# Seven block products instead of eight in a gated feed-forward network on eight cores

### What is the reference?

```python
def reference(x, W, bias, w1, s1, w2, s2, h1, sh1, h2, sh2, w3, s3):   # x: 8 x 2048 x 1024, float32
    ln = lambda t: (t - mean(t)) / sqrt(var(t) + 1e-5)                 # over the last axis
    h = einsum('bsh,oh->bso', ln(x), W) + bias
    x = x + cumsum(h, axis=-1)                                         # W: 1024 x 1024
    t = ln(x)
    h = silu((t @ w1.T) * s1) * ((t @ w2.T) * s2)                      # w1, w2: 4096 x 1024, ternary
    h = gelu((h @ h1.T) * sh1)                                         # h1: 4096 x 4096, exact gelu
    h = gelu((h @ h2.T) * sh2)                                         # h2: 4096 x 4096
    return x + (h @ w3.T) * s3                                         # w3: 1024 x 4096
```

### What was edited?

All feed-forward products are computed by Strassen's scheme with seven products (Winograd's form). Weights and activations are split in 2 x 2 blocks: output features in halves, input features in halves, tokens in halves of 512. A step is now a pair of output tiles (j and its partner in the other half), with seven products into PSUM banks of 512 columns. VectorE forms the sums of weight blocks and of activation blocks (bf16) and adds up products (float32); ScalarE copies out the products that two results share. The activation buffers are full, so the residual x goes to DRAM after the front and comes back before w3. The weights are re-laid on the host, so that each partition reads one long run. In the gate stage there are two buffers of one step each; for h1, h2 and w3 five slots of half the former size.

```diff
+LAYERS = ("h1", "h2", "w3")
+PAIRS = {"h1": 16, "h2": 16, "w3": 4}
+ORDER_FIRST = ("P1", "P2", "P7", "P5", "P6", "P4", "P3")
+ORDER = ("P1", "P7", "P5", "P6", "P2", "P4", "P3")
+GATE_ORDER = ("A1", "G1", "A2", "G2", "A6", "G6", "A5", "G5", "A7", "G7", "A4", "G4", "A3", "G3")
+RHS = {"P1": "B11", "P2": "B21", "P3": "B22", "P4": "T4", "P5": "T1", "P6": "T2", "P7": "T3"}
...
 # sync queue
+                for i in range(ND):
+                    e.wait_ge(v_xadd, ND * c + i + 1)
+                    e.dma_start(out=x1d[c, i * P:(i + 1) * P, :], in_=x_t(i)).then_inc(s_x1s[i], 16)
+                e.wait_ge(s_pe, G[("h2", c, NJ - 1, "P3")])
+                for i in (0, 4, 1, 5, 2, 6, 3, 7):
+                    e.wait_ge(s_x1s[i], 16 * (c + 1))
+                    e.dma_start(out=x_t(i), in_=x1d[c, i * P:(i + 1) * P, :]).then_inc(s_x1l[i], 16)
...
 # gpsimd queue
+            def load_gate(c, j):
+                if j >= 2:
+                    e.wait_ge(s_pe, G[("w12", c, j - 2, "G3")])
+                    e.wait_ge(v_s12, 4 * (NJ * c + j - 1))
+                elif j == 1:
+                    e.wait_ge(s_pe, G[("SS2", c, 0)])
+                elif c > 0:
+                    e.wait_ge(s_pe, G[("w3", c - 1, 3, "P4")])
+                e.dma_start(out=g_raw(j), in_=w12r[j]).then_inc(s_w12[j % 2], 16)
...
 # tensor, gate stage: 14 products of 4 matmuls; "A" is w1, "G" is w2
+            def gate(c, j):
+                for p in GATE_ORDER:
...
+                    elif n == "3":
+                        e.wait_ge(v_add, NADD[("w12", c, j, p[0] + "22")])
...
+                    for k in range(4):
...
+                        m = e.matmul(bank(GB[p]), g_lhs(j, p, k), xin(x, k),
+                                     start=(k == 0 and n in "125"), stop=(k == 3),
+                                     skip_group_check=n in "6743")
+                    m.then_inc(s_pe)
...
 # tensor, h1, h2, w3: 7 products of 16 matmuls
+            def layer_pair(layer, c, j):
+                for p in order_of(j):
...
+                    elif p == "P4":
+                        raw_landed(e, layer, c, j, "d")
+                        e.wait_ge(v_add, NADD[(layer, c, j, "r")])
...
+                    for k in range(16):
+                        if j == 0:
+                            inputs_ready(layer, c, x, k)
+                        m = e.matmul(pbank(layer, j, p), lhs[:, k * P:(k + 1) * P], row(IN[layer][x], k),
+                                     start=(k == 0 and p in ("P1", "P5", "P6", "P7")),
+                                     stop=(k == 15), skip_group_check=p in ("P2", "P3", "P4"))
+                    m.then_inc(s_pe)
...
 # vector
+            def gate_sums(c, j):
+                n = 4 * (NJ * c + j)
+                e.wait_ge(s_w12[j % 2], 16 * (8 * c + j // 2 + 1))
...
+                a, s = g_raw(j), g_sum(j)
+                e.tensor_tensor(g_block(s, 0), g_block(a, 2), g_block(a, 3), ALU.add).then_inc(v_s12)
+                e.tensor_tensor(g_block(s, 2), g_block(a, 0), g_block(a, 2), ALU.subtract).then_inc(v_s12)
+                e.wait_ge(v_s12, n + 1)
+                e.tensor_tensor(g_block(s, 1), g_block(s, 0), g_block(a, 0), ALU.subtract).then_inc(v_s12)
+                e.wait_ge(v_s12, n + 3)
+                e.tensor_tensor(g_block(s, 3), g_block(a, 1), g_block(s, 1), ALU.subtract).then_inc(v_s12)
...
+            def hidden_sums(c, k):
+                i = IN["h1"]
...
+                e.tensor_tensor(row(i["T3"], k), row(i["B22"], k), row(i["B12"], k), ALU.subtract).then_inc(v_t)
...
+                e.tensor_tensor(row(i["T4"], k), row(i["B21"], k), row(i["T2"], k), ALU.subtract).then_inc(v_t)
...
+            def gate(c, j):
...
+                add("A11", "A2", "A1")
+                add("G11", "G2", "G1")
+                gated("11", bank(GB["G2"]))
+                if j + 1 < NJ:
+                    gate_sums(c, j + 1)
+                if j >= 1:
+                    hidden_sums(c, j - 1)
+                add22("A")
+                add22("G")
+                gated("22", bank(GB["G2"]))
+                gated("21", bank(GB["G4"]))
+                add("A12", "A3", "A6")
+                add("G12", "G3", "G6")
+                gated("12", bank(GB["G3"]))
...
+            def layer_pair(layer, c, j):
...
+                if j == 0:
+                    if layer == "h1":
+                        hidden_sums(c, NJ - 1)
+                    else:
+                        for g in range(TG):
+                            between(layer, c, "T3", g)
+                        for g in range(TG):
+                            between(layer, c, "T1", g)
...
+                        for g in range(TG):
+                            between(layer, c, "T2", g)
+                    sum2(layer, c, j)
+                    if layer != "h1":
+                        for g in range(TG):
+                            between(layer, c, "T4", g)
...
+                e.tensor_tensor(q, q, pbank(layer, j, "P6"), ALU.add).then_inc(v_add)
...
+                e.tensor_tensor(r, q, pbank(layer, j, "P7"), ALU.add).then_inc(v_add)
...
+                e.tensor_tensor(pbank(layer, j, "P6"), r, pbank(layer, j, "P5"), ALU.add).then_inc(v_add)
+                sum4(layer, c, j)
```

More of the change, by code:

```diff
@@ L15 @@
 C = 1024
+TH = 512
 NCH = 2
@@ new lines, in numbered, with front_groups, pe_names @@
+def numbered(names):
+    return {name: n + 1 for n, name in enumerate(names)}
+def front_groups(c):
+    names = [("S1", c, 0), ("SS1", c, 0), ("H", c, 0)]
+    for o in range(1, ND):
+        names += [("H", c, o), ("Y", c, o - 1)]
+    return names + [("Y", c, ND - 1), ("S2", c, 0), ("SS2", c, 0)]
+def pe_names():
+    for c in range(NCH):
+        yield from front_groups(c)
+        for j in range(NJ):
+            for p in GATE_ORDER:
+                yield ("w12", c, j, p)
+        for layer in LAYERS:
+            for j in range(PAIRS[layer]):
+                for p in order_of(j):
+                    yield (layer, c, j, p)
@@ new lines, in s_names, with add_names @@
+def s_names():
+    for c in range(NCH):
+        todo = [(layer, c, j) for layer in LAYERS for j in range(PAIRS[layer])]
+        yield (*todo[0], "S1")
+        yield (*todo[0], "S3")
+        for n, pair in enumerate(todo):
+            yield (*pair, "S2")
+            yield (*pair, "S4")
+            if n + 1 < len(todo):
+                yield (*todo[n + 1], "S1")
+                yield (*todo[n + 1], "S3")
+def add_names():
+    for c in range(NCH):
+        for j in range(NJ):
+            for n in ("A11", "G11", "A22", "G22", "A12", "G12"):
+                yield ("w12", c, j, n)
+        for layer in LAYERS:
+            for j in range(PAIRS[layer]):
+                for n in ("q", "r", "c22", "c21", "c12"):
+                    yield (layer, c, j, n)
@@ new lines, in copy_names, with act_names @@
+def copy_names():
+    for c in range(NCH):
+        for j in range(NJ):
+            for n in ("A1", "G1", "A6", "G6", "A7", "G7"):
+                yield ("w12", c, j, n)
+        for layer in LAYERS:
+            for j in range(PAIRS[layer]):
+                yield (layer, c, j, "P1")
+def act_names():
+    for c in range(NCH):
+        for j in range(NJ):
+            for n in ("11", "22", "21", "12"):
+                yield ("w12", c, j, n)
+        for layer in ("h1", "h2"):
+            for j in range(NJ):
+                for n in (("11", "22", "21", "12") if j == 0 else ("22", "11", "21", "12")):
+                    yield (layer, c, j, n)
@@ new lines, in out_names, with gate_names, t_names @@
+def out_names():
+    for c in range(NCH):
+        for j in range(4):
+            for n in (("11", "22", "21", "12") if j == 0 else ("22", "11", "21", "12")):
+                yield ("w3", c, j, n)
+def gate_names():
+    for c in range(NCH):
+        for j in range(NJ):
+            for n in ("11", "22", "21", "12"):
+                yield (c, j, n)
+TG = 8
+def t_names():
+    for c in range(NCH):
+        for n in ("T3", "T1", "T2", "T4"):
+            yield ("w12", c, 0, n)
+        for j in range(NJ):
+            for n in ("T3", "T1", "T2", "T4"):
+                yield ("h1", c, j, n)
+        for layer in ("h2", "w3"):
+            for n in ("T3", "T1", "T2", "T4"):
+                for g in range(TG):
+                    yield (layer, c, g, n)
@@ new lines, in slot_plan @@
+def slot_plan():
+    at = {"c": 0, "a": 1, "d": 2, "b": 3}
+    spare, prev, uses, plan = 4, None, [0] * 5, {}
+    for c in range(NCH):
+        for kind in ("w",) + LAYERS:
+            for j in range(1 if kind == "w" else PAIRS[kind]):
+                if prev is None:
+                    take = dict(at)
+                else:
+                    take = {"c": spare, "a": at["c"], "d": at["a"], "b": at["b"]}
+                    spare = at["d"]
+                freed = {"c": ("d", before(prev)), "a": ("c", prev), "d": ("a", prev), "b": ("b", prev)}
+                for m in "cadb":
```

(285 more changed lines are left out.)

558 lines of the change are left out of this document (313 added, 245 removed).

### What did one profiled run look like?

The page is one execution under the profiler, slowest core; times in us unless marked ns, Lnnn a source line. Parts: engine busy times, 40 slices in busy tenths (PEclk is TensorE's granted clock), DMA queues, the critical chain, the costliest instruction groups (busy, mean ns, idle before and its releaser), DMA issues.

```text
span 2622.0 us, 26015 instructions; the slowest of 8 cores (2612.1 to 2622.0 us)
## 1 busy us (share of the span) xinstructions
PE 2551.8 (97%) x11708; PEld 1147.7 (44%) x11708; DVE 214.9 (8%) x242; ACT 287.6 (11%) x262; POOL 273.1 (10%) x184
## 2 busy tenths in 40 slices
PE   5899998999999999999998999999999999999999
PEld 2344443444444444444433444444444444444444
DVE  4411100000000000000153111000000000000000
ACT  3211110000000000000032111000000000000000
POOL 0000110111111111111100001111111111111110
PEclk9899999999999999999998999999999999999999
DMA  8165698888888888789942447988888888888873
GB/s 146 17 90 71 68 83 75 80 73 75 79 79 73 75 79 79 73 75 112 153 89 43 69 70 74 98 75 74 77 80 74 75 77 80 74 75 78 80 96 65
DMA packets 635724, 208.39 MB, mean 79 GB/s; under 512 B 594400, under 2 KB 631264, under 8 KB 635616
## 3 DMA queue, kind: packets, MB, share of 16 engines
q0 software_dynamic: 629568, 188.76, 73.9%
q1 hardware_dynamic: 4608, 16.78, 2.0%
q10 hardware_dynamic: 1440, 1.19, 0.2%
HBM read 387.06 MB, written 8.39 MB: 151 GB/s over the span
## 4 chain that ended last, share of the span: by engine, by line
PE 94%; DMA 3%; DVE 2%; ACT 1%; issue 0%; ACTq 0%; DVEq 0%; POOLq 0%
PE ps L242 94%; DMA wb<-h1T 2%; DMA bias_sb<-biasc 1%; DVE u_sb L399 1%; DVE v_sb L465 0%; ACTq L494 0%; DVE stat L425 0%; DVE stat L389 0%; ACT v_sb L516 0%; ACT stat L533 0%; DVE v_sb L395 0%; DVE x_sb L431 0%; ACT stat L506 0%; ACT stat L508 0%; DVE stat L414 0%
## 5 line engine op out<-in xcount | busy, mean ns | idle before, releaser
L242 PE MATMUL ps<-v_sb,wb 128*128 128x512 bf16 x6144 | 1334.8, 380 | 16.5 <-DVE v_sb L465 16.3
L242 PE MATMUL ps<-u_sb,wb 128*128 128x512 bf16 x5376 | 1170.1, 380 | 8.1 <-DMA wb<-h1T 8.0
L242 PEld LDWEIGHTS ps<-v_sb,wb 128*128 128x128 bf16 x6144 | 601.7, 98 | 749.3 <-issue 29.3
L242 PEld LDWEIGHTS ps<-u_sb,wb 128*128 128x128 bf16 x5376 | 526.1, 98 | 649.1 <-issue 21.2
L206 POOL DMA_DIRECT2D wb<-h1T x64 | 107.2, 1676 | 788.0 <-PE ps L242 768.4
L206 POOL DMA_DIRECT2D wb<-h2T x64 | 107.2, 1676 | 776.8 <-PE ps L242 776.8
L479 DVE SCALAR_TENSOR_TENSOR x_sb<-ps,s_sb,x_sb 128x1024 f32<-128x1024 f32 x16 | 20.5, 1282 | 1905.6 <-PE ps L242 1905.6
L555 ACT ACTIVATE u_sb<-ps,sh_sb 128x1024 bf16<-128x1024 f32 x64 | 71.3, 1114 | 812.7 <-PE ps L242 812.7
L550 ACT ACTIVATE v_sb<-ps,sh_sb 128x1024 bf16<-128x1024 f32 x64 | 71.3, 1114 | 795.9 <-PE ps L242 795.9
L473 DVE SCALAR_TENSOR_TENSOR u_sb<-ps,s_sb,v_sb 128x1024 bf16<-128x1024 f32 x64 | 82.2, 1284 | 358.5 <-PE ps L242 358.5
L543 ACT ACTIVATE v_sb<-ps,s_sb 128x1024 bf16<-128x1024 f32 x64 | 71.3, 1114 | 357.6 <-PE ps L242 357.6
(11 more groups left out here) (33 smaller groups left out, 103.7 us busy)
## 6 DMA issues: line engine op xcount, KB each, us to landing
wb<-h1T POOLq DMA_DIRECT2D x64, 1024.0 KB, 13.1
wb<-h2T POOLq DMA_DIRECT2D x64, 1024.0 KB, 12.6
wb<-w1T POOLq DMA_DIRECT2D x16, 1024.0 KB, 8.9
wb<-w2T POOLq DMA_DIRECT2D x16, 1024.0 KB, 13.2
wb<-w3T POOLq DMA_DIRECT2D x16, 1024.0 KB, 10.7
x_sb<-xT SPq DMA_DIRECT2D x16, 512.0 KB, 7.7
outT<-x_sb SPq DMA_DIRECT2D x16, 512.0 KB, 3.0
wb<-wT POOLq DMA_DIRECT2D x4, 1024.0 KB, 20.0
```

Source lines behind the costliest of these rows:

```text
L242: return e.matmul(psum_h(name, h), lhs, rhs, start=first, stop=last)
```

### How long did it take before?

| | before |
|---|---|
| time, median of 3 runs | 2634.12 us (2629.79 to 2636.23) |
| profiled execution, its time / span of slowest core | 2623.74 / 2622.0 us |
| TensorE busy, matmuls | 2551.8 us (97%), 11708 |
| VectorE / ScalarE busy | 214.9 us (8%) / 287.6 us (11%) |
| weight queue, share of the 16 engines' span | 73.9% (188.76 MB in 629568 packets) |
| chain that ended last | TensorE 94%, DMA 3%, VectorE 2%, ScalarE 1% |

### What was predicted before the run?

TensorE was taken to bound the kernel: 2634 - 304 (matmuls removed) + 95 (gate stage) + 36 (starts of h2 and w3) + 20 (chunk turn, sums after fronts) = 2481 us; predicted 2480 us, range 2430 to 2550.

### Did it help?

Run time went up by 1.6%.

The changed kernel takes 2677.32 us (median of 4 runs, 2671.15 to 2728.98) against 2635.18 us before: ratio 1.0159, 95% interval 1.0128 to 1.019. It is slower by 1.6%, where 5.9% faster was forecast. In some executions one die ran slower at a lower granted clock (0.94 instead of 0.96 for the changed kernel); ratios and intervals leave these out, the medians and ranges still contain them, so an experiment's lowest time is given too. The profiled execution took 2671.15 us, span 2669.5 us.

The account below looks back on a forecast made before the run.

Parts of the forecast that it names:

- Seven products save 304 us: Feed-forward, 11264 matmuls at 215.6 ns on TensorE: seven products for eight remove 1408 matmuls, worth 304 us.
- No stall in h1, h2 and w3: Steps of h1, h2, w3: 112 matmuls take 24.1 us against about 9 us on VectorE; loads have room, no stall.
- The gate loop: Gate stage: load, weight sums, activation sums, add, A3 and G3 chain to 14.7 to 15.6 us against 12.1; 85 to 110 us lost.
- an earlier load would not help much: Gate stage: VectorE alone needs some 11 us a step, so an early load would not free it much.
- The starts of h2 and w3: First steps of h2 and w3: activation sums ahead of P6 and P4 lose about 9 us, four times, 36 us.
- The turn between chunks and the sums after each front, 20 us: Between chunks, residual stores precede the next x load; with activation sums after each front, this adds some 20 us.
- The way to a slower kernel that the forecast named: Gate stage: a 14.7 us load makes steps 21.4 us, gives back 298 us, about 2684 us in all; slower had chance 0.04.

### Why was the prediction wrong?

The forecast was 2480 us, from 304 us saved and some 150 us given back; measured were 2677 us. The main cause: the change added two waits of TensorE on VectorE's sums, one inside every step of h1, h2 and w3 and one inside every gate step, which together gave back nearly all that the matmuls saved: 72 x 1.84 = 132 us in h1, h2 and w3, and some 160 us in the gate stage (28 steps of 17.8 us on average instead of 12.1), part of that through a lower clock after the gaps, against 304 us. The start, the fronts and the first steps of the stages did the rest. With product P5 moved ahead of P7 and the gate load released one pair of products earlier, so that the first wait was gone in all but 6 steps and the second cut from 100 to 40 us, the same seven-product kernel took 2443 us, 0.9277 of the time before (0.9258 to 0.9296).

- **Seven products save 304 us: right.** 1408 fewer matmuls at 215.6 ns. With P5 moved ahead of P7, a step of h1 ran at 24.17 us, its 112 matmuls at that rate to 0.1%.
- **No stall in h1, h2 and w3: this step failed.** The forecast compared sums of work, 9 us of VectorE in a step of 24. But the weights of product P6 are written in place over those of P5, P5 ran directly ahead of P6, and so the 1.23 us of that sum and the signals around it lay bare between two products: 1.84 us in each of 72 steps, whatever VectorE's load. The order of the products was in the diff, and so was the in-place sum. Putting P7 between them took the kernel from 1.0159 to 0.9709 of the time before, 119 us, with nothing else touched.
- **The gate loop: right in kind, too small.** The chain of load, sums, add and the last two products was forecast at 14.7 to 15.6 us, and 85 to 110 us lost; the steps took 16 to 20 us and the stage lost 173 us more than before. Load (8.4 us) and sums (4.3 us) were sized well. The term that was mis-sized is the last: the products A3 and G3 took 2.9 us on average and up to 3.5 instead of 1.7. TensorE had stood still for 3.6 us on average just before, and in the step that was read closely the granted clock of these 8 matmuls was 0.50, 1.2 GHz instead of 2.4. About 1 us more went to the gaps between release, issue and the first sum. The forecast also held that an earlier load would not help much, because VectorE alone needs some 11 us a step; releasing the load one product pair earlier gave 109 us back. Leaving the load alone and moving the weight sums behind the adds that A3 and G3 wait for gave about as much or more, 2549.89 us in one run, so neither the load's length nor the amount of VectorE's work held the steps at 16 to 20 us.
- **The starts of h2 and w3: near.** 36 us were forecast for the activation sums that stand ahead of P6 and P4 in a first step; these four steps took 30.6 to 32.4 us, together 30 us over 24.15 each, 7 of them the wait that every step has.
- **The turn between chunks and the sums after each front, 20 us: near.** The second front lost 10 us more than before; the sums after the fronts are inside the gate stage's 173, where the first step of each chunk took 24 us. The forecast had no term for the start: the first matmul came 15 us later, as below.
- **The way to a slower kernel that the forecast named** was a gate load of 14.7 us, with 2684 us. The time came close to that by accident: the load took 8.5 us.

By stage, after against before: matmuls -303.5, start +15, fronts +10, gate stage +173, h1 +56, h2 +70, w3 and the end +27, together +47 us of span.

The gate stage of the best variant, with both edits, still loses 82 us; with the late weight sums it lost some 65, but these were not tried together with P5 ahead of P7.

### What carries over to other kernels?

When a change cuts TensorE's work and adds sums on another engine, don't compare the busy times of the engines. Go through the products in the order of issue, and for each one ask which operation writes its operand, and what that operation has to wait for: an operand written in place over that of the product just before costs its full time every round, and a single reordering hides it. Where an engine's queue is strictly in order, an operation that waits for a transfer holds up everything behind it, so put it where its data will have come, and behind what TensorE needs next; release a buffer with its own last reader, not with the end of the step.

### What did the hardware show that was not expected?

A gap of some 4 us in every step is dearer than its length. In two steps of the changed kernel's gate stage TensorE stood still for 3.5 and 4.2 us before A3, and the 8 matmuls after it took 3.5 and 3.6 us; after the second gap their granted clock was 0.50. With the load released earlier, the gap was shorter in most steps; after one of 2.15 us a run of 48 matmuls that began with such a group took 10.52 us, 219 ns each, at a granted clock of 1.00, and the clock of the stage from 110 to 330 us rose from 0.86 to 0.95; in h1, with gaps of 1.66 us, it stayed at 1.00. The Trainium skill, "TensorE: Matmul & The Clock Gate", Part 1, says that the default state is throttled and that activity releases the throttle; the trace agrees with that, with 0.50 right after a long gap and 1.00 in h1, where TensorE was busy 392 of 422 us.

The first matmul waits for the small constants, and these landed later, although they are the same transfers. The constants' last one in the changed kernel, from the list of DMA issues in the first 60 us (KB, us to landing):

```profile
bias_sb<-biasc ACTq DMA_DIRECT2D x1, 4.0 KB, 36.3
```

Before it was 20.6 us. In the same 60 us the weight queue moved 720 packets with 3.15 MB, before 4365 with 4.40 MB, so its packets were four times as large on average. The Trainium skill, "DMA: Bandwidth & Descriptors", section "Queues, rings and completion order", says that each DMA engine takes turns between its queues packet by packet. By that, larger packets beside small ones would delay the small ones. The two traces agree, but the Trainium skill means by a packet there a group of descriptors, and nothing here shows that the profile counts the same unit; nor did a run change the packets alone, so this stays an argument.

With the long runs the weight queue took 42.5% of the engines' span instead of 73.9% for the same 188.76 MB, and yet a single gate load of 1024 KB landed in 8.5 us, against 8.9 us for the first of a pair before: the runs freed the queue and hardly shortened the wait for one load.
